# Attention rows kept as 17 rows per head: four loads per group in place of five

## The chip, the cores and the metric

The kernel runs on one core of a Trainium2 chip. A time is the device time of one execution in microseconds (us); it is compared as a median of several executions. An execution under the hardware profiler gives the trace that is read below.

## What is computed

The reference runs four layers on 4096 rows (4 batches of 1024) of width 256. The change lies at the end of the first layer's attention and the beginning of the layer that follows it. Cut to that:

```python
# attention A: 16 heads of 16 dimensions, causal
attn = softmax(q @ k.T / 4)                  # per batch and head
out = concat_over_heads(attn @ v) @ Wo.T     # 4096 x 256
x = x + out
# then, in front of the experts (the routed layer)
h = layernorm(x)
t = h * rsqrt(mean(h * h) + 1e-5) * norm_scale
logits = t @ gate_w + gate_b                 # 8 experts, two are picked per row
x = x + h + weighted_expert_outputs(t)       # the experts follow in the next stages
```

The attention leaves, for every head, 16 unnormalised value sums and the sum of the weights; the division of the first by the last is done in the stage that is changed.

## The kernel before

The program is a row of stages on one core, each with an instruction stream written out for each engine and semaphores between them. The attention stage (`attend_a`) writes its results turned, that is with dimensions as rows and time as columns, to a buffer in device memory, `o_dram`: 16 units (a batch and four of its heads) of 128 rows by 1024 columns. A head has a block of 32 rows (`PAD`) there, of which the first 16 are values, the 17th is the sum of weights, and the others are not used. The last writes of it are issued by ScalarE (ACT) at line 598.

The stage that is changed, `out_rows`, goes over the 32 tiles of 128 rows of x. Two tiles make a group of 256 columns of `o_dram`, numbered q from 0 to 15. For each tile j it

1. turns the four units' results back into rows on TensorE (PE): `rows(j)`, four transposes of 68 by 128 at line 867, from the on-chip buffer `Ot` into `p_r`;
2. takes the reciprocals of the 16 sums (`inverse_sums`, line 968) and multiplies the 256 values by them (`attended`, line 976), both on VectorE (DVE);
3. turns that (`turn_out`, line 876), copies it on ACT (`out_turned`, line 928), multiplies by Wo (`multiply`, line 886) and adds x (`add`, line 983);
4. normalises it in two steps (lines 987 to 1013 on DVE, 942 on ACT), turns the result (`turn`, line 895) and takes the logits of the experts (`logits`, line 906).

These are software-pipelined by hand: PE's step j holds `rows(j)`, `turn_out(j - 1)`, `multiply(j - 2)`, `turn(j - 8)` and `logits(j - 9)`, in this order, and there are 42 steps.

`Ot` has 68 partitions and three slots of groups (`DEEP`). Its partitions are 64 values, 16 for each of the unit's four heads, and then the four sums. A group takes five DMAs: `load_values` issues one for each head h (line 811, 16 partitions by 4 units by 256 columns, 64 rows of 1 KB), and `load_sums` one for the four sums (line 814, 4 partitions by 4 units by 256 columns, 16 rows of 1 KB). Each of the three slots has a semaphore (`o_in`) that `rows` waits for at line 863, once with the count for five DMAs.

SyncE (SP) issues most of the stage's DMAs in one order: the values of heads 0 to 2 of group 0, `wo`, all of group 1, three small tables, and then in a loop: group i + 2, a quarter of an expert's second weights (`load_w2(i)`, line 829, 256 KB), and from the eighth pass on every other pass a store of four tiles of t and of four tiles of x (`store`, lines 835 and 841, 512 KB each; one more store of 128 KB at line 858). The load of group q waits until `rows` has read group q - 3. ACT issues the sums and head 3 of group 0 at its start, and nothing else in this stage.

In the attention stage three lines matter for reading the trace. `load_heads` loads keys at line 105 and queries at line 107; the queries' source is repeated with a leading dimension of n copies, n being 3, 2 or 1 (`Q_RUNS`), so that its outermost dimension is n and not the partitions:

```python
for c, r, n in runs:
    ...
    sp.dma_start(g["Qst"][c * DK:(c + n) * DK, s, :, :].rearrange("p h t -> p (h t)"),
                 q_part.broadcast_to([n, DK, HG * S])).then_inc(g["kq_in"], 16)
```

Of the kernel before, what the change touches and what calls it, by code (L numbers as in the profile page):

```python
# [9 lines left out]
ALU = mybir.AluOpType  # L10
# [3 lines left out]
P = 128  # L14
# [6 lines left out]
H, DK = 16, 16  # L21
HG = 4
# [735 lines left out]
def out_rows(nc, mem, g, o_dram, t_dram, acc):  # L758
# [3 lines left out]
    C = DK + 1  # L762
    DEEP = 3
    Ot = mem.sb("Ot", [HG * C, DEEP, HG, 2 * P])
    rec = mem.sb("rec", [P, 2, H])
    On = mem.sb("On", [P, 2, D])
# [8 lines left out]
    p_r = mem.ps("p_r", [P, 2, 512])  # L775
# [5 lines left out]
    o_in = [mem.sem(f"o_in{s}") for s in range(DEEP)]  # L781
    rows_done, rec_done, on_done, to_done, onT_done, px_done, x_done = (
        mem.sem(s) for s in ("rows_d", "rec_d", "on_d", "to_d", "onT_d", "px_d", "x_d"))
# [15 lines left out]
    def t_of(j):  # L799
        return g["R"][:, 8 + j % (T_GROUPS * GROUP), :]  # L800
# [4 lines left out]
    def turned_rows_of(q):  # L805
        b, at = 2 * q // QB, 2 * q % QB * P
        return o_dram[b * HG:(b + 1) * HG, :, at:at + 2 * P].rearrange("u (h c) t -> h c u t", c=PAD)

    def load_values(eng, q, heads):
        for h in heads:  # L810
            eng.dma_start(Ot[DK * h:DK * (h + 1), q % DEEP], turned_rows_of(q)[h, 0:DK]).then_inc(o_in[q % DEEP], 16)

    def load_sums(eng, q):
        eng.dma_start(Ot[DK * HG:C * HG, q % DEEP], turned_rows_of(q)[:, DK]).then_inc(o_in[q % DEEP], 16)

    with nc.Block(no_gpsimd_drain=True) as block:
        @block.sync
        def _(sp):
            def load(q):
                if q >= DEEP:  # L820
                    sp.wait_ge(rows_done, 2 * (q - DEEP) + 2)
                if q == NT // 2 - QB // 2:
                    sp.wait_ge(g["last_out"], 16 * U)
                load_values(sp, q, range(HG))
                load_sums(sp, q)

            def load_w2(i):
                e, k = i // 2, i % 2
                sp.dma_start(g["w2"][:, e, 2 * k:2 * k + 2, :], g["mlp2"][e, 2 * k * P:2 * (k + 1) * P, :]
                             .rearrange("(k p) n -> p k n", p=P)).then_inc(g["w_in"], 16)  # L830

            def store(c):
                rows = slice(GROUP * c * P, GROUP * (c + 1) * P)
                sp.wait_ge(t_done, GROUP * (c + 1))
                sp.dma_start(t_dram[rows, :].rearrange("(t p) d -> p t d", p=P),
                             g["R"][:, 8 + GROUP * (c % T_GROUPS):8 + GROUP * (c % T_GROUPS + 1), :]
                             ).then_inc(t_out[c % T_GROUPS], 16)
                if GROUP * (c + 1) > HELD:
                    return
                sp.wait_ge(added, GROUP * (c + 1))  # L840
                sp.dma_start(acc[rows, :].rearrange("(t p) d -> p t d", p=P),
                             g["X"][:, GROUP * c:GROUP * (c + 1), :]).then_inc(x_out, 16)

            load_values(sp, 0, (0, 1, 2))
            sp.dma_start(wo[:, :, :], g["WoT"].rearrange("(k p) n -> p k n", p=P)).then_inc(w_in, 16)
            load(1)
            sp.dma_start(srep[:, :], g["scale"].partition_broadcast(P)).then_inc(c_in, 16)
            sp.dma_start(gw[:, :, :], g["gate_w"].rearrange("(k p) e -> p k e", p=P)).then_inc(c_in, 16)
            sp.dma_start(g["gb"][:, :], g["gate_b"].partition_broadcast(P)).then_inc(c_in, 16)
            for j in range(0, STEPS + 4, 2):  # L850
                if j // 2 + 2 < NT // 2:
                    load(j // 2 + 2)
                if j // 2 < NT // 2:
                    load_w2(j // 2)
                if j >= 14 and j % 4 == 2 and (j - 14) // 4 < NT // GROUP:
                    store((j - 14) // 4)
                if j == 14:
                    sp.dma_start(acc[T:T + P, :], g["X"][:, 0, :]).then_inc(x_out, 16)

        @block.tensor  # L860
        def _(pe):
            def rows(j):
                pe.wait_ge(o_in[j // 2 % DEEP], 16 * (HG + 1) * (j // 2 // DEEP + 1))
                if j >= 2:
                    pe.wait_ge(on_done, j - 1)
                for u in range(HG):
                    mm = pe.transpose(p_r[:, j % 2, u * HG * C:(u + 1) * HG * C],
                                      Ot[:, j // 2 % DEEP, u, j % 2 * P:(j % 2 + 1) * P], g["ident"][0:HG * C, 0:HG * C])
                mm.then_inc(rows_done, 1)

            def turn_out(j):
                pe.wait_ge(on_done, j + 1)
                if j >= 1:
                    pe.wait_ge(onT_done, j)
                for k in range(KD):
                    mm = pe.transpose(p_o[:, k * P:(k + 1) * P], On[:, j % 2, k * P:(k + 1) * P], g["ident"][:, :])
                mm.then_inc(to_done, 1)

            def multiply(j):
                pe.wait_ge(onT_done, j + 1)  # L880
                if j == 0:
                    pe.wait_ge(w_in, 16)
                if j >= 2:
                    pe.wait_ge(x_done, j - 1)
                for k in range(KD):
                    mm = pe.matmul(p_x[:, j % 2, 0:D], OnT[:, j % 2, k * P:(k + 1) * P], wo[:, k, :],
                                   start=(k == 0), stop=(k == KD - 1))
                mm.then_inc(px_done, 1)

            def turn(j):  # L890
                pe.wait_ge(t_done, j + 1)
                if j >= 2:
                    pe.wait_ge(tT_done, j - 1)
                for k in range(KD):
                    mm = pe.transpose(p_t[:, j % 2, k * P:(k + 1) * P], t_of(j)[:, k * P:(k + 1) * P], g["ident"][:, :])
                mm.then_inc(tp_done, 1)

            def logits(j):
                if j < NT - 2:
                    pe.wait_ge(tT_done, j + 1)  # L900
                else:
                    pe.wait_ge(tT_last, j - (NT - 2) + 1)
                if j == 0:
                    pe.wait_ge(c_in, 48)
                for k in range(KD):
                    mm = pe.matmul(p_l[:, E * j:E * (j + 1)], tT[:, j % 2, k * P:(k + 1) * P], gw[:, k, :],
                                   start=(k == 0), stop=(k == KD - 1), skip_group_check=True)
                mm.then_inc(l_done, 1)

            for j in range(STEPS):  # L910
                if j < NT:
                    rows(j)
                if 0 <= j - 1 < NT:
                    turn_out(j - 1)
                if 0 <= j - 2 < NT:
                    multiply(j - 2)
                if 0 <= j - 8 < NT:
                    turn(j - 8)
                if 0 <= j - 9 < NT:
                    logits(j - 9)  # L920

        @block.scalar
        def _(act):
# [24 lines left out]
                    act.wait_ge(l_done, j - 1)  # L948
                act.copy(tT[:, j % 2, :], p_t[:, j % 2, 0:D]).then_inc(tT_done, 1)

            load_sums(act, 0)
            load_values(act, 0, (3,))
            for j in range(STEPS):
                if 0 <= j - 9 < NT - 2:
                    turned(j - 9)
# [8 lines left out]
        def _(dve):  # L964
            def inverse_sums(j):
                dve.wait_ge(rows_done, j + 1)
                rows = p_r[:, j % 2, 0:H * C].rearrange("p (u c) -> p u c", u=HG)
                dve.reciprocal(rec[:, j % 2, :].rearrange("p (u h) -> p u h", u=HG), rows[:, :, HG * DK:HG * C]
                               ).then_inc(rec_done, 1)

            def attended(j):
                dve.wait_ge(rec_done, j + 1)
                if j >= 2:
                    dve.wait_ge(to_done, j - 1)
                rows = p_r[:, j % 2, 0:H * C].rearrange("p (u c) -> p u c", u=HG)
                dve.tensor_tensor(On[:, j % 2, :].rearrange("p (u h d) -> p u h d", u=HG, d=DK),
                                  rows[:, :, 0:HG * DK].rearrange("p u (h d) -> p u h d", d=DK),
                                  rec[:, j % 2, :].rearrange("p (u h) -> p u h", u=HG).unsqueeze(3).to_broadcast([P, HG, HG, DK]),
                                  ALU.mult).then_inc(on_done, 1)

            def add(j):
                dve.wait_ge(px_done, j + 1)
# [1203 lines left out]
def program(nc, a, out):  # L2186
# [6 lines left out]
    with ExitStack() as whole:  # L2193
# [41 lines left out]
        with ExitStack() as span:  # L2235
            g["p_l"] = Mem(nc, span).ps("p_logits1", [P, 512])
            phase(out_rows, "a3_", o_dram, t_dram, x_dram)
            phase(rank, "r1_", t_dram, w_dram, x_dram)
# [45 lines left out]
```

## Time and profile before

| | us |
|---|---|
| median of three runs | 1738.96 (1737.72 to 1739.15) |
| the profiled execution's own time | 1737.67 |
| its span, first to last instruction | 1735.9 |
| the changed stage, first load issued to last matmul | 565 to 644 |

The page of the profile lists busy time per engine, the span in slices, the DMA queues, and the groups of instructions by line. The queues are named there: q1 is SP's, q10 is ACT's. "DMA share" in a view by stretches is the mean busy share of the core's 16 DMA engines. A DMA is carried out as packets; in this stage a packet is a row of 1 KB, and a completion is told by packets of 4 bytes, which the view of the queues counts among its packets. The granted clock (PEclk) is the share of TensorE's full clock that it was given. The landing of most DMAs of this stage is not told by the trace, but the wait of PE for them is.

### The profile page before, as it was taken

Reading aid. Unit: us, or ns where it says so; the run is one execution under the profiler, and the core shown is the slowest. Engines: PE = TensorE matmul, PEld = TensorE weight load, DVE = VectorE, ACT = ScalarE, POOL = GpSimd, SP = SyncE. Lnnn points to the kernel's source line nnn. Section 1 sums busy time; section 2 is a strip of 40 time slices with the busy share of each in tenths; the row PEclk is TensorE's granted clock in tenths of the full one; section 3 lists DMA queues with packets and bytes.
Section 4 is the critical chain, followed back from the end, with each engine's and each line's share of the span. In section 5 each row is a group of like instructions: output and inputs, shape, how many; then the busy total and the mean of one; then the engine's idle time right before and its main releaser. Section 6 shows DMA issues by size and latency. Waiting matters only on the chain. (4 is left out here: it accounts for less than half of the span.)

```text
span 1735.9 us, 35902 instructions
## 1 busy us (share of the span) xinstructions
PE 1622.0 (93%) x11174; PEld 1196.2 (69%) x11175; DVE 1269.2 (73%) x2641; ACT 1046.3 (60%) x1845; POOL 796.7 (46%) x776
## 2 busy tenths in 40 slices
PE   8989999999998886999999997899965999999998
PEld 4544444444443775999999997445445999999997
DVE  5688888888882786777777775478876777777775
ACT  4436777677777455666666663557564666666663
POOL 4541211112122223666666663325642666666664
PEclk9999999999999886999999999899965999999999
DMA  5755445353531763223322223201121222233222
GB/s 164 190 148 116 114 116 126 96 136 101 129 97 50 180 210 92 47 47 49 48 48 47 47 46 63 79 1 49 49 93 49 45 47 48 48 48 49 48 45 37
DMA packets 102667, 140.85 MB, mean 81 GB/s; under 512 B 18160, under 2 KB 86768, under 8 KB 99504
## 3 DMA queue, kind: packets, MB, share of 16 engines
q1 hardware_dynamic: 65266, 90.53, 19.8%
q0 software_dynamic: 31808, 37.32, 13.6%
q10 hardware_dynamic: 5502, 11.88, 2.0%
q8 instruction: 45, 0.74, 0.2%
q14 instruction: 46, 0.38, 0.1%
HBM read 74.21 MB, written 56.69 MB: 75 GB/s over the span
## 5 line engine op out<-in xcount | busy, mean ns | idle before, releaser
L633 DVE TENSOR_REDUCE mx<-a_p_sn 128x2 f32<-128x256 f32 (+1 forms) x600 | 333.4, 626 | 60.7 <-PE a_p_sn L670 50.9
L607 ACT ACTIVATE a_Pt<-a_p_st 128x512 f32<-128x512 f32 (+2 forms) x606 | 294.0, 592 | 123.7 <-PE a_p_st L689 123.4
L1446 ACT COPY R<-values_then_w 128x1024 f32 x280 | 279.1, 1044 | 28.1 <-issue 22.2
L1395 PE MATMUL e_p_g<-e_tT,R 128*128 128x128 f32 x2272 | 280.6, 277 | 0.9 <-ACT e_tT L1438 0.9
L1395 PE MATMUL e_p_l<-e_tT,R 128*128 128x128 f32 x2272 | 277.2, 275 | 0.0
L1407 PE MATMUL e_p_y<-w,e_hid 128*128 x1136 | 269.4, 380 | 5.8 <-DVE e_hid L1513 5.8
L1395 PEld LDWEIGHTS e_p_g<-e_tT,R 128*128 128x128 f32 x2272 | 268.3, 194 | 1.8 <-ACT e_tT L1438 1.7
L1395 PEld LDWEIGHTS e_p_l<-e_tT,R 128*128 128x128 f32 x2272 | 265.7, 192 | 0.1
L584 POOL TENSOR_SCALAR_AFFINE_SELECT a_Pt<-a_Pt 128x512 f32<-128x512 f32 x128 | 81.4, 637 | 356.6 <-ACT a_Pt L607 356.6
L1407 PEld LDWEIGHTS e_p_y<-w,e_hid 128*128 128x128 f32 x1136 | 205.1, 191 | 28.2 <-issue 6.2
L670 PE MATMUL a_p_sn<-Kst,Qst 96*128 96x128 bf16 (+1 forms) x720 | 220.1, 332 | 1.9 <-PEq L161 1.8
L689 PE MATMUL a_p_st<-Qst,Kst 99*128 99x512 bf16 (+2 forms) x744 | 205.5, 329 | 6.2 <-DMA Qst<-a_mT 3.4
L1296 POOL DMA_INDIRECT xs<-t_rows,token x142 | 154.6, 1089 | 86.7 <-DVE token L1229 42.2
L1467 ACT ACTIVATE e_sig<-e_glu 128x512 f32<-128x512 f32 x142 | 89.4, 630 | 155.9 <-DVE e_glu L1499 155.8
L1497 DVE TENSOR_TENSOR e_glu<-e_p_g,b 128x512 f32<-128x512 f32 x142 | 98.1, 691 | 108.4 <-PE e_p_g L1395 108.2
L1302 POOL DMA_INDIRECT wt<-pick_weights,pick x142 | 149.0, 1050 | 43.3 <-issue 43.3
L1364 POOL DMA_INDIRECT out<-e_y,result x71 | 115.0, 1620 | 94.2 <-ACT e_y L1454 91.3
L1364 POOL DMA_INDIRECT x_rows<-e_y,result x71 | 115.0, 1620 | 93.6 <-ACT e_y L1454 90.8
L1503 DVE TENSOR_TENSOR e_lin<-e_p_l,b 128x512 f32<-128x512 f32 x142 | 98.2, 691 | 77.7 <-PE e_p_l L1395 77.7
L1454 ACT ACTIVATE e_y<-e_yb,wt 128x256 f32<-128x256 f32 x142 | 72.2, 508 | 128.4 <-DVE e_yb L1480 128.4
L704 PE MATMUL a_p_o<-a_Pt,a_Vst 128*32 128x512 f32 (+3 forms) x1536 | 137.4, 490 | 0.7 <-POOL a_Pt L584 0.7
L670 PEld LDWEIGHTS a_p_sn<-Kst,Qst 96*128 96x128 bf16 x720 | 69.9, 98 | 83.3 <-DVE mx L633 34.4
(232 smaller groups left out, 2383.4 us busy)
## 6 DMA issues: line engine op xcount, KB each, us to landing
qk_parts<-a_part SPq DMA_DIRECT2D x64, 192.0 KB, 3.2
a_Vst<-values_then_w SPq DMA_DIRECT2D x16, 512.0 KB, 18.3
values_then_w<-in_mlp SPq DMA_DIRECT2D x16, 512.0 KB, 4.6
t_rows<-R SPq DMA_DIRECT2D x16, 512.0 KB, 3.2
Kst<-qk_parts SPq DMA_DIRECT2D x14, 384.0 KB
Qst<-qk_parts SPq DMA_DIRECT2D x14, 384.0 KB
o_rows<-a_OT ACTq DMA_DIRECT2D x16, 256.0 KB, 2.0
o_rows<-xs ACTq DMA_DIRECT2D x16, 256.0 KB, 8.2
```

The costliest lines, as they stand in the source:

```text
L607: act.activation(weights(kb, slice(h, h + n), a, b), key_scores(u, i)[:, 0:n * (b - a)].rearrange("p (n w) -> p n w", n=n), ACT.Exp, scale ...
L633: dve.tensor_reduce(mx[:, hs[0]:hs[-1] + 1, place], p_sn[:, (s + k) % RING, 0:w * len(hs)].rearrange("p (h w) -> p h w", w=w), AX.X, ALU.m ...
L670: mm = pe.matmul(out, Qst[0:ROWS, s, h, qb * P:(qb + 1) * P], Kst[0:ROWS, s, h, k0:k0 + kw], start=True, stop=True, skip_group_check=True)
L689: mm = pe.matmul(key_scores(u, i)[:, j * (b - a):(j + 1) * (b - a)], Kst[0:ROWS + MROWS, s, h0 + j, kb * P:(kb + 1) * P], Qst[0:ROWS + MRO ...
L704: mm = pe.matmul(p_o[PAD * h:PAD * (h + 1), c, a:512], Vst[:, s, kb, PAD * h:PAD * (h + 1)], weights(kb, h, 512 * c + a, 512 * (c + 1)), s ...
L1296: pool.indirect_dma_start(out=g["xs"][:, j % 2, :], out_offset=None, in_=t_dram, in_offset=bass.IndirectOffsetOnAxis(ap=g["token"][:, j:j ...
L1302: pool.indirect_dma_start(out=g["wt"][:, j:j + 1], out_offset=None, in_=w_dram, in_offset=bass.IndirectOffsetOnAxis(ap=g["pick"][:, j:j + ...
L1364: pool.indirect_dma_start(out=acc, out_offset=bass.IndirectOffsetOnAxis(ap=g["result"][:, j:j + 1], axis=0), in_=y[:, j % 2, :], in_offset ...
L1395: mm = pe.matmul(bank[:, s, c * P:(c + 1) * P], copied[:, s, k, at:at + P], tT[:, s, k * P:(k + 1) * P], start=(k == 0), stop=(k == KD - 1))
L1407: mm = pe.matmul(p_y[:, s, 0:D], hid[:, s, k * P:(k + 1) * P], g["w2"][:, bass.ds(e, 1), k, :].rearrange("p a n -> p (a n)"), start=(k == ...
L1446: act.copy(copied[:, s, :, cols], g["w1"][:, bass.ds(e, 1), :, cols].rearrange("p a k n -> p (a k) n")).then_inc(copied_done, 1)
L1503: dve.tensor_tensor(columns(lin), columns(p_l), bias(1), ALU.add).then_inc(l_read, 1)
```

## The change

The on-chip buffer's partitions are ordered by head: 17 partitions for each of the four heads, its 16 values and then its sum. One DMA loads a head's 17 partitions (17 by 4 units by 256 columns, 68 rows of 1 KB), and so a group takes four DMAs. The counts of the wait, and the patterns by which the two DVE instructions read the turned rows, follow. Of groups 0 and 1, SP issues the loads of heads 0 and 1, and ACT those of heads 2 and 3. The bytes loaded are the same.

```diff
-    def load_values(eng, q, heads):
+    def load_heads_of(eng, q, heads):
         for h in heads:
-            eng.dma_start(Ot[DK * h:DK * (h + 1), q % DEEP], turned_rows_of(q)[h, 0:DK]).then_inc(o_in[q % DEEP], 16)
-
-    def load_sums(eng, q):
-        eng.dma_start(Ot[DK * HG:C * HG, q % DEEP], turned_rows_of(q)[:, DK]).then_inc(o_in[q % DEEP], 16)
+            eng.dma_start(Ot[C * h:C * (h + 1), q % DEEP], turned_rows_of(q)[h, 0:C]).then_inc(o_in[q % DEEP], 16)
...
-                load_values(sp, q, range(HG))
-                load_sums(sp, q)
+                load_heads_of(sp, q, range(HG))
...
-            load_values(sp, 0, (0, 1, 2))
+            load_heads_of(sp, 0, (0, 1))
             sp.dma_start(wo[:, :, :], g["WoT"].rearrange("(k p) n -> p k n", p=P)).then_inc(w_in, 16)
-            load(1)
+            load_heads_of(sp, 1, (0, 1))
...
-                pe.wait_ge(o_in[j // 2 % DEEP], 16 * (HG + 1) * (j // 2 // DEEP + 1))
+                pe.wait_ge(o_in[j // 2 % DEEP], 16 * HG * (j // 2 // DEEP + 1))
...
-            load_sums(act, 0)
-            load_values(act, 0, (3,))
+            load_heads_of(act, 0, (2, 3))
+            load_heads_of(act, 1, (2, 3))
...
-                rows = p_r[:, j % 2, 0:H * C].rearrange("p (u c) -> p u c", u=HG)
-                dve.reciprocal(rec[:, j % 2, :].rearrange("p (u h) -> p u h", u=HG), rows[:, :, HG * DK:HG * C]
-                               ).then_inc(rec_done, 1)
+                rows = p_r[:, j % 2, 0:H * C].rearrange("p (h c) -> p h c", c=C)
+                dve.reciprocal(rec[:, j % 2, :].unsqueeze(2), rows[:, :, DK:C]).then_inc(rec_done, 1)
...
-                dve.tensor_tensor(On[:, j % 2, :].rearrange("p (u h d) -> p u h d", u=HG, d=DK),
-                                  rows[:, :, 0:HG * DK].rearrange("p u (h d) -> p u h d", d=DK),
-                                  rec[:, j % 2, :].rearrange("p (u h) -> p u h", u=HG).unsqueeze(3).to_broadcast([P, HG, HG, DK]),
-                                  ALU.mult).then_inc(on_done, 1)
+                dve.tensor_tensor(On[:, j % 2, :].rearrange("p (h d) -> p h d", d=DK), rows[:, :, 0:DK],
+                                  rec[:, j % 2, :].unsqueeze(2).to_broadcast([P, H, DK]), ALU.mult).then_inc(on_done, 1)
```

## Rows read from the trace of the kernel before

**Rows 1.** Stretches of the changed stage: busy time of each engine, clock, DMA.
```profile
core 0: us, PE busy (x) PEld busy (x) DVE busy (x) ACT busy (x) POOL busy (x), PEclk, DMA share, GB/s
565.00:569.20 4.20, 0.05 (x1) 0.05 (x1) 0.00 (x0) 0.00 (x0) 0.00 (x0) 0.53 0.66 202
569.20:640.00 70.80, 66.89 (x492) 57.99 (x493) 59.57 (x214) 42.27 (x109) 19.60 (x27) 0.93 0.83 219
...
569.00:574.00 5.00, 4.20 (x20) 3.34 (x21) 1.95 (x6) 0.75 (x2) 0.00 (x0) 0.50 0.46 127
600.00:627.00 27.00, 27.00 (x219) 23.99 (x218) 24.90 (x90) 18.03 (x47) 9.56 (x14) 1.00 0.85 259
```

**Rows 2.** Who waited for whom, 565 to 640 us: total, times, longest.
```profile
PE a_p_r L867 <- DMA a_Ot<-o_rows: 7.6, 4, 5.7
```

**Rows 3.** Timeline of PE: start, us, line, how many; the last groups and the end.
```profile
625.49 0.45 PE L867 MATMUL a_p_r<-ident,a_Ot 68*128 68x68 f32 x4
627.45 0.44 PE L867 MATMUL a_p_r<-ident,a_Ot 68*128 68x68 f32 x4
627.95 1.03 PE L886 MATMUL a_p_x<-a_wo,a_OnT 128*128 128x256 f32 x4
629.51 0.44 PE L867 MATMUL a_p_r<-ident,a_Ot 68*128 68x68 f32 x4
634.14 0.43 PE L895 MATMUL a_p_t<-ident,R 128*128 128x128 f32 x2
```

**Rows 4.** Timeline at the stage's start: some lines of SP, PE and ACT.
```profile
564.99 1.73 SPq L811 DMA_DIRECT2D a_Ot<-o_rows  x3
...
569.15 1.17 PE L867 MATMUL a_p_r<-ident,a_Ot 68*128 68x68 f32 x8 [5.69 <-DMA a_Ot<-o_rows]
571.40 0.37 ACT L928 COPY a_OnT<-a_p_o 128x256 f32<-128x256 f32 x1 [7.28 <-PE a_p_o L876]
572.59 1.92 PE L886 MATMUL a_p_x<-a_wo,a_OnT 128*128 128x256 f32 x4
```

**Rows 5.** The loads' issues: count, duration ns min/median/max, first and last start.
```profile
L811 SPq DMA_DIRECT2D a_Ot<-o_rows x63: 302/428/1680, 565.0 to 621.0; - x63
L811 ACTq DMA_DIRECT2D a_Ot<-o_rows x1: 395/395/395, 565.3 to 565.3; - x1
...
L814 SPq DMA_DIRECT2D a_Ot<-o_rows x15: 332/332/343, 569.2 to 621.5; - x15
```

**Rows 6.** DMA queues, 565.9 to 568.5 us: packets, MB, share of 16 engines.
```profile
q10 hardware_dynamic: 100, 0.08, 14.4%
```

**Rows 7.** A query load of three copies: its issue, and queues 94.1 to 97 us.
```profile
89.47 0.72 ACTq L107 DMA_DIRECT2D Qst<-qk_parts  x1
...
q10 hardware_dynamic: 22, 0.18, 19.7%
```

**Rows 8.** A query load of two copies: its issue, and queues 109.6 to 113.4 us.
```profile
105.89 0.64 ACTq L107 DMA_DIRECT2D Qst<-qk_parts  x1
...
DMA packets 25, 0.20 MB, mean 54 GB/s; under 512 B 0, under 2 KB 0, under 8 KB 0
q10 hardware_dynamic: 25, 0.20, 12.7%
```

**Rows 9.** Query loads of three and two copies together: issues, and queues 174 to 179 us.
```profile
158.66 0.79 SPq L107 DMA_DIRECT2D Qst<-qk_parts  x1
159.96 0.67 SPq L107 DMA_DIRECT2D Qst<-qk_parts  x1
...
DMA packets 58, 0.30 MB, mean 60 GB/s; under 512 B 9, under 2 KB 9, under 8 KB 31
q1 hardware_dynamic: 49, 0.29, 13.7%
```

**Rows 10.** Queues 637 to 642 us: a store of t alone.
```profile
q1 hardware_dynamic: 528, 0.52, 30.4%
```

**Rows 11.** Queues 0.7 to 7 us; ACT's q10 holds one load of 256 KB.
```profile
q10 hardware_dynamic: 272, 0.26, 12.5%
```

**Rows 12.** Queues 565.9 to 640 us, the changed stage.
```profile
q1 hardware_dynamic: 17532, 15.93, 80.7%
```

**Rows 13.** Instructions by line, 565 to 640 us: count, busy us, mean ns.
```profile
L976 DVE TENSOR_TENSOR a_On<-a_p_r,a_rec 128x256 f32<-128x256 f32 x32 | 13.4, 417 | 0.3
L968 DVE RECIPROCAL a_rec<-a_p_r 128x16 f32<-128x16 f32 x32 | 7.8, 245 | 34.5 <-PE a_p_r L867 34.5
```

More of the change, by code:

```diff
@@ L974, in attended @@
                     dve.wait_ge(to_done, j - 1)
-                rows = p_r[:, j % 2, 0:H * C].rearrange("p (u c) -> p u c", u=HG)
-                dve.tensor_tensor(On[:, j % 2, :].rearrange("p (u h d) -> p u h d", u=HG, d=DK),
-                                  rows[:, :, 0:HG * DK].rearrange("p u (h d) -> p u h d", d=DK),
-                                  rec[:, j % 2, :].rearrange("p (u h) -> p u h", u=HG).unsqueeze(3).to_broadcast([P, HG, HG, DK]),
-                                  ALU.mult).then_inc(on_done, 1)
+                rows = p_r[:, j % 2, 0:H * C].rearrange("p (h c) -> p h c", c=C)
+                dve.tensor_tensor(On[:, j % 2, :].rearrange("p (h d) -> p h d", d=DK), rows[:, :, 0:DK],
+                                  rec[:, j % 2, :].unsqueeze(2).to_broadcast([P, H, DK]), ALU.mult).then_inc(on_done, 1)
             def add(j):
```

## The prediction

> **What bounds the kernel now.** I read the changed stage by stretches first [rows 1]: the reader should see that in its steady part, 600 to 627 us, TensorE (PE) is busy for 27.00 of 27.00 us at a granted clock of 1.00, that is at the upper level of 2.4 GHz, while VectorE (DVE) and ScalarE (ACT) have slack. So the stage is PE's, and a group of two tiles takes 629.51 - 625.49 = 4.02 us [rows 3]. Then the waits [rows 2]: PE waits for the loads of `Ot` four times, 7.6 us in all, and one of these, 5.7 us, is the wait for group 0 at the stage's start [rows 4]. After that the loads cost 1.9 us in the whole stage. That is all that faster loads can win. What slower loads can lose is not bounded like that: a group must land every 4.02 us, three groups deep.
>
> **The loads, and how many DMA engines carry one.** The bytes are the same: before, 4 x 64 + 16 = 272 rows of 1 KB per group, after, 4 x 68 = 272. What changes is the outermost dimension of the transfers, from 16 and 4 partitions to 17. The trace shows that a transfer isn't always carried by all 16 engines. Between 565.9 and 568.5 us ACT's queue holds exactly one load of 16 partitions and the load of the four sums; it has 100 packets, 80 of them the rows of 1 KB, and so 20 completion packets [rows 6]. A transfer of 128 partitions leaves 16 of these (528 packets for 512 rows [rows 10]). So 16 + 4: the four-partition load ran on four engines. The query loads at line 107 show it in time: with two copies outermost, 12.7% of 16 engines are busy, which is 2.0 engines, and they move 54 GB/s, 27 GB/s each [rows 8]; with three copies 19.7%, which is 3.2 [rows 7]. In each of these the outermost dimension was cut into equal shares, one for each engine: 2, 3, 4, and sixteen shares of 16 or 128. Seventeen partitions have no equal shares but one share of 17, or 17 shares of one, and no transfer here had more than 16. I take one engine. The rows leave one other reading open, sixteen unequal shares (a rival, below).
>
> The Trainium skill speaks to this directly ("DMA: Bandwidth & Descriptors", section "Why a DMA increments its semaphore by 16 and not by 1"): a DMA is given the largest number of engines, up to 16, that divides the slowest dimension of both sides, and 127 partitions are among its examples of one engine. By that rule the loads of 17 run on one engine each, and the unequal shares of the rival don't occur. The trace agrees for 2, 3 and 4; no run here has shown a prime above 16 yet.
>
> **Do the four loads share that engine?** SyncE (SP) issued a query load of three copies at 158.66 us and one of two copies at 159.96 us [rows 9]: 384 KB over three engines and 256 KB over two are 128 KB for each engine, at 27 GB/s 4.9 us. On five different engines both would have ended before 170 us. Between 174 and 179 us 27 packets of 8 KB still run (58 less the 31 that are smaller), with 13.7% of 16 engines busy, 2.2 engines [rows 9]. So they queue on the same few engines. I take all loads of 17 on one engine, those that ACT issues too; for these no row says so, and if they had another engine only groups 0 and 1 would gain, some 13 us (half of each, 272 KB, at the price below).
>
> **The price of a KB on one engine.** From three rows. One load of 256 KB on ACT's queue: 12.5% of 16 engines over 6.3 us is 12.6 us for 256 KB, 49.2 ns each [rows 11]. A store of 512 KB alone: 30.4% of 80 us is 24.3 us, 47.5 ns [rows 10]. The whole stage now, with all engines crowded: 80.7% of 16 x 74.1 us is 957 us for 15.93 MB (15,557 KB), 61.5 ns [rows 12]. Packets of 8 KB are the lower end: 27 GB/s, 37.9 ns per KB [rows 8]. I take 49.2, of the same kind: a load of 1 KB rows with little beside it.
>
> **The sum.** The engine must carry, before group 15 has landed: 16 x 272 = 4352 KB of rows, and a sixteenth of everything that SP issues ahead of group 15's load: `wo` 16 KB, the scale table 8, thirteen quarters of w2 at 16 each (208), three pairs of stores at 64 (192), the single store at line 858 (8). Together 4784 KB x 49.2 ns = 235.4 us. The first load is issued at 565.0; I give it 1 us to begin (0 to 4.2, the time in which a whole group lands now [rows 1]). So PE can begin group 15 at 566 + 235.4 = 801.4 us, against 627.45 us now [rows 3]: 174 us later. The engine doesn't run dry: load q waits for group q - 3, and two groups (26.8 us of its work) are queued behind that. A group takes it some 15 us, so PE, DVE (59.57 us of work in 70.80 [rows 1]) and ACT all wait for it, and everything else of the stage is hidden under it.
>
> Behind group 15 the same steps follow as now. PE, however, will have worked for two tiles in every 15 us. At the stage's start, after waiting, it was granted 0.50 (1.2 GHz) [rows 1], and its four matmuls by Wo took 1.92 us [rows 4] against 1.03 at full clock [rows 3]. The steps from 627.45 to 634.14 us, 6.7 us [rows 3], would grow by up to 0.86 of that, 5.8 us; ACT and DVE steps hide some. I add 4 (0 to 8).
>
> Together 174 + 4 = 178 us on the profiled execution's 1737.67 us, which lies 1.3 us below the median of the runs: 1915.7, say 1916 us.
>
> **The other edits, under that cover.** The fifteen sums loads that leave SP (332 ns each [rows 5]) free 5 us of its issuing, and nobody waits for that. ACT issues four loads where it issued two; two more of about 0.4 us [rows 5], in front of its first copy, for which it idles 7.28 us now [rows 4]. If the queue takes no more rows, ACT and SP stand at the issue; behind ACT's wait its first copy, behind SP's the quarters of w2 and the stores, which are needed only when the stage is over, and the one engine is busy all the same. The transposes keep their number and 68 partitions. DVE's two reads of the turned rows have the same 16 runs of 16 values, now 17 apart: I take no change of 417 and 245 ns [rows 13]; nothing excludes a little less; at the other end, double, it is 32 x 0.66 = 21 us, hidden in the 174. Without that cover DVE's slack of 70.8 - 59.6 = 11.2 us [rows 1] hides the first half, and 10 us would be left over.
>
> **Rivals.**
> *It works as it reads* (not slower): each load is cut into sixteen shares, unequal by one row. It decides at the point where no engine gets more than a group's period, 4.02 us / 49.2 ns = 82 of the 272 KB; then PE is the bound again and only waits can go. SP's issues for group 0 end one load of 0.43 us and part of another earlier (three took 1.73 us [rows 4]), some 0.8 us, and of the later 1.9 us all can go [rows 2]: 0.8 to 2.7 us, I say 2, 1735.7 us. For it: nothing in the rows forbids unequal shares. Against it: no transfer in the rows shows one.
> *One engine for each load, but four different ones*: 68 x 49.2 ns = 3.3 us for each load side by side, 13.4 engine-us per 4.02 us, which 16 engines carry. Only group 0 is later, by about 1 us: 1738.7 us. Against it speaks the queueing of the two query loads [rows 9].
>
> **How the numbers follow.** One shared engine 0.86, sixteen shares 0.09, different engines 0.04, and 0.01 for a slowdown by something else. A measurement of this kernel can tell about 0.2% (3.5 us) from no change. The first is far slower; the second mostly lies within it, with 0.02 for faster; the third within. So faster 0.02, same 0.11, slower 0.87. The range is the likeliest case's: at 37.9 ns a KB 181.3 us, 120 us later, 1858; at 61.5 ns 294.2 us, 233 later, and with 8 for the clock 1978. It leaves out the two rivals (0.13) and some 0.05 of the likeliest.
>
> **What would show it.** Right: in the queue view a load of 17 leaves one completion packet, so a group four instead of 68; in the stage the DMA share falls to about a sixteenth plus what w2 and the stores take; PE waits for `Ot` about 10 us before each group, some 170 us in all; groups come 13 to 15 us apart; loads of w2 land late; PE's clock is low in the stage; DVE's two instructions keep their means. Wrong: a DMA share as now and groups 4 us apart (sixteen shares, or different engines); groups about 13 us apart but the stage's end earlier than the sum (price per KB nearer 38); or a period over 18 us (one engine slower by itself than the crowded rows).

## The result: 1900.8 us against 1738.4 us

| | kernel before | changed kernel |
|---|---|---|
| median | 1738.38 us (1737.72 to 1739.15) | 1900.76 us (1899.35 to 1902.78) |
| profiled execution, time and span | 1737.67, 1735.9 | 1899.35, 1897.6 |

The ratio is 1.0935 (95% interval 1.0917 to 1.0953): 162 us slower. A ratio here, and in the experiments, is taken over all of the runs and is not the quotient of the two medians, from which it can differ by 0.1%. All of the loss lies in the changed stage. From the first load's issue to the last matmul it took 644.14 - 564.99 = 79.15 us before, and takes 806.36 - 565.63 = 240.73 us now, 161.6 more; what lies ahead of it and behind it is as long as it was.

The first view is that of the changed kernel by stretches, with the columns of [rows 1]: the wait for group 0, the groups up to group 15, the tail, and a piece from the middle.

```profile
core 0: us, PE busy (x) PEld busy (x) DVE busy (x) ACT busy (x) POOL busy (x), PEclk, DMA share, GB/s
565.60:581.70 16.10, 0.00 (x0) 0.00 (x0) 0.00 (x0) 0.00 (x0) 0.00 (x0) 0.52 0.16 52
581.70:785.70 204.00, 94.03 (x418) 80.06 (x418) 53.37 (x184) 34.20 (x87) 16.68 (x23) 0.58 0.20 62
785.70:806.40 20.70, 18.70 (x94) 16.71 (x94) 10.69 (x34) 9.22 (x24) 2.90 (x4) 0.66 0.47 165
600.00:690.00 90.00, 42.09 (x188) 35.72 (x189) 24.12 (x84) 15.91 (x40) 7.26 (x10) 0.60 0.14 42
```

Up to group 15 no engine is busy for half of the time, and in the piece from the middle the DMA share is 0.14 where it was 0.85 [rows 1]. So nothing that the page calls an engine bounds this part of the stage, and neither do all 16 DMA engines together. The waits of PE and the times at which it begins a group say what does; two tiles make a group, and only its first tile waits. The first row of the times is ScalarE's issue of its four loads, at the stage's start.

```profile
PE a_p_r L863 <- DMA a_Ot<-o_rows: 127.3, 16, 17.6
```

```profile
565.63 12.81 ACTq L811 DMA_DIRECT2D a_Ot<-o_rows  x4
...
581.74 1.17 PE L863 MATMUL a_p_r<-ident,a_Ot 68*128 68x68 f32 x8 [17.64 <-DMA a_Ot<-o_rows]
...
606.27 0.72 PE L863 MATMUL a_p_r<-ident,a_Ot 68*128 68x68 f32 x4 [8.01 <-DMA a_Ot<-o_rows]
...
619.49 0.71 PE L863 MATMUL a_p_r<-ident,a_Ot 68*128 68x68 f32 x4 [8.20 <-DMA a_Ot<-o_rows]
...
632.81 0.72 PE L863 MATMUL a_p_r<-ident,a_Ot 68*128 68x68 f32 x4 [8.08 <-DMA a_Ot<-o_rows]
...
785.76 0.72 PE L863 MATMUL a_p_r<-ident,a_Ot 68*128 68x68 f32 x4 [5.81 <-DMA a_Ot<-o_rows]
...
804.61 1.75 PE L902 MATMUL p_logits<-a_gw,a_tT 128*128 128x8 f32 x8
```

Before, PE waited four times, 7.6 us in all [rows 2], and began a group every 4.02 us [rows 3]; now it waits for all 16 groups, and the three in the middle of these rows come 13.2 and 13.3 us apart. The queue view of two such groups shows what the DMA engines do meanwhile: 40 slices of 0.66 us, first their busy tenths, then GB/s.

```profile
DMA  0000000000006600000000000000000673000000
GB/s 23 23 23 23 22 23 23 36 23 23 22 32 192 203 25 23 23 23 22 23 23 23 23 22 23 23 23 23 22 23 23 87 230 111 20 22 23 23 23 23
DMA packets 1097, 1.09 MB, mean 41 GB/s; under 512 B 40, under 2 KB 1096, under 8 KB 1096
```

The flat 22 to 23 GB/s is what the reader is to see. It never falls to zero, so the queue never runs dry, and it never rises while the loads of `Ot` are all that runs. The two humps are quarters of w2, moved at some 200 GB/s; the 40 small packets in this view are the 16 completions of each and one for each of eight loads of 17. In kind the plateau is like [rows 8], where two engines moved 54 GB/s in packets of 8 KB. A piece of it without w2, 616 to 625 us, gives the number of engines and the price:

```profile
DMA packets 204, 0.21 MB, mean 23 GB/s; under 512 B 3, under 2 KB 204, under 8 KB 204
q1 hardware_dynamic: 204, 0.21, 6.8%
```

The share of 6.8% of 16 engines is 1.09 engines, and the three loads that ended in this piece left one completion packet each: one engine. It moved 201 rows of 1 KB in 9 us, 22.9 GB/s or 44.8 ns for each KB.

How many engines finished these loads is told by the packets of the whole execution, before and after:

```profile
DMA packets 102667, 140.85 MB, mean 81 GB/s; under 512 B 18160, under 2 KB 86768, under 8 KB 99504
```

```profile
DMA packets 101643, 140.85 MB, mean 74 GB/s; under 512 B 17136, under 2 KB 85744, under 8 KB 98480
```

The bytes are the same, and the small packets are fewer by 1024 = 16 groups x (68 - 4): a group's five loads left 4 x 16 + 4 completions, its four loads leave one each.

The issuing queues stand still in front of the full engine. SyncE's issues, with the columns start, duration, line and count, are no longer 0.4 us each [rows 5]:

```profile
569.77 7.59 SPq L811 DMA_DIRECT2D a_Ot<-o_rows  x2
...
584.16 12.91 SPq L811 DMA_DIRECT2D a_Ot<-o_rows  x4
597.12 3.18 SPq L825 DMA_DIRECT2D w<-in_mlp  x1
600.34 10.06 SPq L811 DMA_DIRECT2D a_Ot<-o_rows  x4
```

ScalarE's four took 12.81 us together (the first row of the times above).

### The profile page after: what moved, and what is told of

The parts are those of the page before. It is cut to its first block and busy times, and to the rows that moved or that the text cites. A ratio compares the mean times of both kernels' runs of the same rounds, so it can differ in the third digit from the quotient of the medians.

```text
span 1897.6 us, 35886 instructions
## 1 busy us (share of the span) xinstructions
PE 1665.9 (88%) x11174; PEld 1231.4 (65%) x11175; DVE 1271.5 (67%) x2641; ACT 1046.5 (55%) x1845; POOL 797.9 (42%) x776
## 2 busy tenths in 40 slices
DMA packets 101643, 140.85 MB, mean 74 GB/s; under 512 B 17136, under 2 KB 85744, under 8 KB 98480
## 5 line engine op out<-in xcount | busy, mean ns | idle before, releaser
L863 PE MATMUL a_p_r<-ident,a_Ot 68*128 68x68 f32 x128 | 21.5, 322 | 127.3 <-DMA a_Ot<-o_rows 127.3
```

## The experiments

The theory: a load of 17 partitions is carried by one DMA engine, all of them by the same one, and the stage takes as long as that engine needs for its KB. The rivals: the new layout itself is slow (placing rows 17 apart, or VectorE's reads); the split start over two queues does harm; a load of 17 is slow by itself, with each load on an engine of its own. Each ratio is against runs of the kernel before that were taken beside the experiment; their median was 1737.51 us for 18 rows, the old loads, the split start and the 32 rows, 1740.27 for 19 rows, the fifth load and the one and two heads, 1739.55 for the last two.

### Eighteen rows in place of seventeen

```diff
-    C = DK + 1
+    C = 18
...
-                dve.reciprocal(rec[:, j % 2, :].unsqueeze(2), rows[:, :, DK:C]).then_inc(rec_done, 1)
+                dve.reciprocal(rec[:, j % 2, :].unsqueeze(2), rows[:, :, DK:DK + 1]).then_inc(rec_done, 1)
```

> The changed kernel with 18 rows per head in place of 17 (the 18th row is never read), so 72 partitions, and four loads per group as in the change. Theory (the engines of a load are the largest number up to 16 that divides its partitions): nine engines per load, 32 KB for each engine and group, 1.5 us at 45.8 ns per KB, hidden; 1736 to 1740 us, nine completion packets per load. Rival (powers of two alone): two engines, 144 KB each and group, (2304 + 432) x 45.8 ns = 125 us until group 15 has landed, about 1805 us. Rival (anything that is not a multiple of 16, above 16, gets one engine): (4608 + 432) x 45.8 ns = 231 us, about 1912 us.

Measured 1736.70 us against 1737.51, ratio 1.0005 (0.9996 to 1.0015). One more row for each head, and so more bytes, and the whole loss of 162 us is gone. The page's count of packets, and PE's starts of three tiles, which are 2.0 us apart again:

```profile
DMA packets 102411, 141.11 MB, mean 81 GB/s; under 512 B 17648, under 2 KB 86512, under 8 KB 99248
```

```profile
614.77 0.45 PE L863 MATMUL a_p_r<-ident,a_Ot 72*128 72x72 f32 x4
616.73 0.45 PE L863 MATMUL a_p_r<-ident,a_Ot 72*128 72x72 f32 x4
618.79 0.45 PE L863 MATMUL a_p_r<-ident,a_Ot 72*128 72x72 f32 x4
```

Small packets rose by 17648 - 17136 = 512 against the changed kernel, that is 64 loads x (9 - 1): nine engines for each. Eighteen is no power of two and no multiple of 16, so both rivals of this run fall with it: what counts is the largest divisor up to 16, which for 18 is nine.

### Nineteen rows

The same edit with `C = 19`.

> The changed kernel with 19 rows per head in place of 17 (two are never read), four loads per group. Theory (19 has no divisor up to 16 but 1): one engine again, 304 KB per group, 16 x 32 KB more than with 17, 512 x 45.8 ns = 23 us more, about 1924 us. Rival (17 is slow for another reason, the sum's partition or the number of rows being odd by one): about 1737 us as with 18 rows.

Measured 1920.22 us, ratio 1.1035 (1.1002 to 1.1067), 4 us under the expected 1924. Nineteen is back on one engine, and dearer than 17 by its two rows. By the stage alone it is 262.93 us against 240.73, 22.2 more where 23 were expected, and the small packets are those of the changed kernel (17137 against 17136), one completion for each load. So the loss comes and goes with the divisors of the number of rows and not with the number of bytes or the place of the sum.

### The new layout with the old loads

```diff
-            eng.dma_start(Ot[C * h:C * (h + 1), q % DEEP], turned_rows_of(q)[h, 0:C]).then_inc(o_in[q % DEEP], 16)
+            eng.dma_start(Ot[C * h:C * h + DK, q % DEEP], turned_rows_of(q)[h, 0:DK]).then_inc(o_in[q % DEEP], 16)
+
+    def load_sums(eng, q):
+        eng.dma_start(Ot[DK:HG * C:C, q % DEEP], turned_rows_of(q)[:, DK]).then_inc(o_in[q % DEEP], 16)
...
```

> The changed layout of 17 rows per head and its DVE reads are kept, and so is the start that is split over two queues; only the loads are put back to five per group: four of 16 partitions and one of the four sums, which lie 17 partitions apart. Theory (one DMA engine carries every load of 17): the whole loss goes, and PE's first waits shrink by 0.8 to 2.7 us against the kernel before, so about 1736.5 us, groups 4.0 us apart, 68 completion packets per group. Rival (the layout costs: scattered partitions, or DVE's reads of runs 17 apart): the loss stays in part; 1746 us if DVE's two instructions double, up to 1900 us if the placing of the rows on chip is what slows the transfers.

Measured 1739.80 us, ratio 1.0011 (1.0002 to 1.0021). The layout is cleared: with loads of 16 and 4 the loss is gone but for 0.1%, and VectorE's two instructions at the new pattern take what they took [rows 13]:

```profile
L977 DVE TENSOR_TENSOR a_On<-a_p_r,a_rec 128x256 f32<-128x256 f32 x32 | 13.4, 419 | 0.3
L970 DVE RECIPROCAL a_rec<-a_p_r 128x16 f32<-128x16 f32 x32 | 7.9, 246 | 38.3 <-PE a_p_r L867 38.2
```

The 0.8 to 2.7 us that I expected of the earlier start didn't come: the stage took 647.01 + 1.75 - 568.52 = 80.24 us, against 79.15 before.

### The split start alone

The kernel before, with this edit:

```diff
-            load_values(sp, 0, (0, 1, 2))
+            load_values(sp, 0, (0, 1))
...
-            load(1)
+            load_values(sp, 1, (0, 1))
...
-            load_values(act, 0, (3,))
+            load_values(act, 0, (2, 3))
+            load_values(act, 1, (2, 3))
+            load_sums(act, 1)
```

> The kernel before, with the third part of the change alone: of groups 0 and 1 SyncE issues the values of heads 0 and 1, ScalarE the sums and heads 2 and 3. Theory: PE's first wait ends 0.8 us earlier and the later waits lose up to 1.9 us, 1736 to 1737.6 us. Rival (the transfers of the two queues share the same engines and issuing is not what group 0 waits for): no change, 1738.4 us, PE's first wait 5.7 us as before.

Measured 1739.07 us, ratio 1.0014 (1.0003 to 1.0025): nothing won, if anything 0.1% lost. PE's first waits in it:

```profile
566.21 0.95 SPq L811 DMA_DIRECT2D a_Ot<-o_rows  x2
...
570.84 1.17 PE L867 MATMUL a_p_r<-ident,a_Ot 68*128 68x68 f32 x8 [6.16 <-DMA a_Ot<-o_rows]
574.46 0.71 PE L867 MATMUL a_p_r<-ident,a_Ot 68*128 68x68 f32 x4 [1.41 <-DMA a_Ot<-o_rows]
```

Group 0 begins 4.63 us behind its first issue; before it was 569.15 - 564.99 = 4.16 [rows 4]. The issuing did end earlier, and the data didn't come earlier; group 1 came later, 8.25 us behind the first issue where it was 6.67.

### A fifth load of seventeen

```diff
-    Ot = mem.sb("Ot", [HG * C, DEEP, HG, 2 * P])
+    Ot = mem.sb("Ot", [(HG + 1) * C, DEEP, HG, 2 * P])
...
+    def load_once_more(eng, q):
+        eng.dma_start(Ot[C * HG:C * (HG + 1), q % DEEP], turned_rows_of(q)[0, 0:C]).then_inc(o_in[q % DEEP], 16)
...
```

> The changed kernel with a fifth load of 17 per group, head 0 once more, into 17 partitions that nobody reads; PE's wait counts it. Theory (one engine carries all of them, 45.8 ns per KB as in the changed kernel): 16 x 68 KB x 45.8 ns = 50 us more, about 1951 us, groups 3.1 us further apart. Rival (each load has an engine for itself and something else is slow): 0 to 3 us more, about 1902 us.

Measured 1948.03 us, ratio 1.1195 (1.1139 to 1.1250): 47 us above the changed kernel (45 when each is set against the kernel before that ran beside it), 50 were expected, and 0 to 3 by the rival. Two groups begin as follows:

```profile
616.79 0.72 PE L869 MATMUL a_p_r<-ident,a_Ot 68*128 68x68 f32 x4 [10.81 <-DMA a_Ot<-o_rows]
...
632.89 0.72 PE L869 MATMUL a_p_r<-ident,a_Ot 68*128 68x68 f32 x4 [10.66 <-DMA a_Ot<-o_rows]
```

They are 16.1 us apart: a fifth load beside four doesn't run beside them, it queues behind them.

### Two heads, and one head, by seventeen

In the changed layout, `n` is 17 for the heads named and 16 for the others, whose sums come by one more load:

```diff
+            n = C if h < 2 else DK
+            eng.dma_start(Ot[C * h:C * h + n, q % DEEP], turned_rows_of(q)[h, 0:n]).then_inc(o_in[q % DEEP], 16)
...
+        eng.dma_start(Ot[2 * C + DK:HG * C:C, q % DEEP], turned_rows_of(q)[2:HG, DK]).then_inc(o_in[q % DEEP], 16)
...
```

> The changed layout; heads 0 and 1 are loaded by 17 partitions, heads 2 and 3 by 16 partitions, and their two sums by a load of 2 partitions. Theory (cost goes with the KB on the one engine): 136 + 8 + 8 KB per group for the busiest engine, 16 x 152 + 432 = 2864 KB x 45.8 ns = 131 us, group 15 at about 698 us in place of 627, about 1810 us. Rival (a load of 17 is slow by itself and all four run side by side): as in the changed kernel, about 1900 us.

> The changed layout; head 0 alone is loaded by 17 partitions, heads 1 to 3 by 16, and their three sums by a load of 3 partitions. Theory: 68 + 12 + 4 = 84 KB per group and 27 of other transfers, 111 KB x 45.8 ns = 5.1 us against PE's 4.02 us per group, so a little over the point from which it decides: 1776 KB x 45.8 ns = 81 us, group 15 at about 648 us in place of 627, about 1759 us. Rival (a load of 17 is slow by itself): about 1900 us; rival (a single load per group is hidden): about 1738 us.

Measured 1820.85 us (ratio 1.0464, 1.0433 to 1.0494) and 1774.76 us (1.0199, 1.0156 to 1.0242). Both lie between the ends, in the order of their KB, and neither rival holds; but they are 11 and 16 us above what I expected. (In the first text the two sums count 8 KB for the busiest engine; shared by two engines they are 4. The small packets, 512 and 768 more than in the changed kernel but for one, are those of 36 and 52 completions a group: the loads of two and three partitions leave two and three.) With one head alone PE waits for 11 of the 16 groups:

```profile
PE a_p_r L868 <- DMA a_Ot<-o_rows: 26.8, 11, 9.1
```

So even a single load of 17 per group is past the point from which it decides. The five runs on one line, with the mean distance of groups between the third and the ninth, ahead of the stores, and the KB of the busiest engine in a group, a sixteenth of w2 among it:

| loads of one engine per group | KB | us apart | ns per KB |
|---|---|---|---|
| one of 17 | 100 | 5.2 | 52 |
| two of 17 | 164 | 8.1 | 50 |
| four of 17 | 288 | 13.2 | 46 |
| four of 19 | 320 | 14.6 | 46 |
| five of 17 | 356 | 16.2 | 45 |

The distance goes with the KB, at a price that rises from 45 to 52 ns where the engine has more short loads among the long ones. In [rows 12], with short loads only and all engines crowded, the price was 61.5. Whether the beginnings of transfers or the other engines' traffic make it was not told apart.

The price is not all of the 11 and 16 us. With two heads group 15 begins 139.5 us behind the first issue, where 133 were expected, and the tail behind it takes 20.1 us, where it took 16.7 before. With one head the engine had carried its 1412 KB up to group 12, counted as in the prediction's sum, at 52.0 ns, 8.7 us more than at 45.8. The last three groups no longer wait for a load: PE itself paces them, at the lower of its two levels, and in a stretch of them it is busy without a pause:

```profile
642.00:660.00 18.00, 18.00 (x78) 15.67 (x78) 8.81 (x31) 6.22 (x17) 3.73 (x6) 0.50 0.71 221
```

A tile takes 3.76 us there, so a group takes 7.5 us, where PE needs 4.02 at full clock [rows 3] and the DMA engine 5.2. From group 12 to group 15 it took 21.2 us, 4.5 more than 364 KB at 45.8 ns. PE had waited 3.98 and 2.70 us for loads just before, for groups 10 and 12. Near the point from which the loads decide, PE's lower clock behind its waits is thus a part of the loss. (The kernel before, too, was 1.9 us slower beside these two runs than beside the changed kernel.)

### All 32 rows of each head in one load

```diff
-    C = DK + 1
+    C = 32
...
-            eng.dma_start(Ot[C * h:C * (h + 1), q % DEEP], turned_rows_of(q)[h, 0:C]).then_inc(o_in[q % DEEP], 16)
+        eng.dma_start(Ot[:, q % DEEP], o_dram[b * HG:(b + 1) * HG, :, at:at + 2 * P].rearrange("u p t -> p u t")).then_inc(o_in[q % DEEP], 16)
...
```

> The changed kernel with all 32 rows of a head's block loaded, so that a group is one DMA of 128 partitions, twice the bytes (512 KB); PE turns 128 partitions in place of 68. Theory: sixteen engines, 32 KB each and group, 1.6 to 2.0 us per group, hidden; but PE is the bound, and its four transposes per tile write 128 columns in place of 68: 0.44 us for four now, about 0.75 if each takes what a transpose of 128 columns takes (0.39 us for two), so 32 x 0.3 = 10 us more, less 2 us of waits: about 1746 us. Rival (transposes cost the same whatever their columns, one issue per group frees the queue): 1735 to 1737 us.

Measured 1741.16 us, ratio 1.0023 (1.0014 to 1.0033). Twice the bytes on 16 engines are hidden; what is paid for is PE, whose four transposes take more columns:

```profile
615.72 0.64 PE L864 MATMUL a_p_r<-ident,a_Ot 128*128 128x128 f32 x4
617.86 0.63 PE L864 MATMUL a_p_r<-ident,a_Ot 128*128 128x128 f32 x4
```

0.64 us where they took 0.44 [rows 3], and a tile every 2.14 us in place of 2.0; I had expected 0.75 us and twice the loss.

### The same loads from GpSimd's queue

All loads of 17 issued by GpSimd, none by SyncE and ScalarE; six groups ahead of its other work of the stage, the sums of x, and then a group in front of every second sum:

```diff
-                load_heads_of(sp, q, range(HG))
...
+                load_heads_of(pool, q, range(HG))
```

> The changed kernel with its loads of 17 issued by GpSimd, on its own queue, in place of SyncE's and ScalarE's; group q waits as before for group q - 3. Theory A (the one engine belongs to the shape of the load, whatever the queue): groups 12 to 13 us apart, 1880 to 1900 us. Theory B (that queue gives each load another engine, or all sixteen): the loads run side by side, groups 4 us apart, only the start later by GpSimd's issuing, some 1 us for each of four loads: 1740 to 1745 us. In both the bytes are those of the changed kernel.

Measured 1778.72 us, ratio 1.0231 (1.0207 to 1.0255): between the two, so each expectation missed. The view of the line shows GpSimd's own price, 1.06 us for an issue, 4.2 for a group:

```profile
L811 POOL DMA_DIRECT2D a_Ot<-o_rows x64: 1057/1060/1352, 563.7 to 660.0; - x64
```

```profile
PE a_p_r L852 <- DMA a_Ot<-o_rows: 34.8, 6, 18.8
```

Groups are 3 to 9 us apart, so this queue doesn't put them all on one engine as the other two do. Two costs can be read. PE waits 34.8 us in place of 7.6 [rows 2], 18.8 of them for group 0. And behind two of these waits (4.30 and 2.54 us) PE runs at the lower level for some 15 us each time, with hardly a pause:

```profile
625.00:640.00 15.00, 15.00 (x66) 13.13 (x66) 7.72 (x27) 5.35 (x14) 12.09 (x13) 0.50 0.81 157
```

Two groups take 15 us there, where two take 8 at full clock. Whether the sums of x, which share GpSimd with the issues, delayed loads was not tested, and how the queue shares such a load stays open.

### Eighteen rows with the old order of issue

The 18 rows, with group 0 issued as before the change (SyncE heads 0 to 2, ScalarE head 3) and group 1 by SyncE alone.

> 18 rows per head (nine engines for each load) and the order of issue of the kernel before: of group 0 SyncE issues heads 0 to 2 and ScalarE head 3, and group 1 is SyncE's alone. Theory (the split over two queues made groups 0 and 1 land later, 4.6 and 7.6 us behind the first issue against 4.2 and 6.7 before): the stage from first issue to last matmul takes 77.5 to 78.5 us in place of 78.5, about 1736 us. Rival (the split start is not what delays them): 78.5 us again, 1737 us.

Measured 1740.12 us against 1739.55, ratio 1.0006 (0.9995 to 1.0017), and the stage takes 643.55 + 1.75 - 566.90 = 78.40 us where 18 rows with the split start took 639.26 + 1.75 - 562.52 = 78.49. So the rival holds: the split neither helps nor harms there. With the two ratios above that is all that can be said of it: no gain, and at most 0.25% of loss. No version tried beats the kernel before by more than a measurement can tell.

## Why the prediction was right, step by step

**One engine for a load.** Right, and shown three ways: the 1024 completions fewer, the plateau of 22.9 GB/s at a share of 1.09 engines, and 17, 18 and 19 rows with one, nine and one engine. The rule that I cited from the Trainium skill ("DMA: Bandwidth & Descriptors", section "Why a DMA increments its semaphore by 16 and not by 1") holds for every number tried here on the queues of SyncE and ScalarE: 2, 3, 4, 16, 17, 18, 19. The rival of sixteen unequal shares is gone.

**All on the same engine, ScalarE's too.** Right. Four loads on four engines would have landed some 3 us after they began (68 KB at 45.8 ns each); PE began group 0 at 581.74 us, 16.1 us behind the first issue, with half of its loads from ScalarE, and the fifth load added 3 us to every group.

**The price.** This is the term that was mis-sized. I took 49.2 ns for each KB, from a load that I called one with little beside it [rows 11]; that reading was wrong, as SP's queue was at 63.5% of the 16 engines in the same stretch. Group 15 began at 785.76 us, so the engine carried its 4784 KB in 785.76 - 566.63 = 219.1 us, 45.8 ns each. That is under the 47.5 of the store [rows 10], the lower of the two near rows. 3.4 ns x 4784 KB are 16.3 us, and the profiled execution lies 16.7 us under the predicted 1916.

Where the size came from can be seen in the stretch from 616 to 625 us. Read as I read [rows 10] and [rows 11], by the share of 16 engines, it gives 6.8% of 144 us for 201 KB, 48.7 ns each, hardly less than the 49.2; by the time that passed it is 44.8. One engine's packets add up to 6.8%, which is more than a sixteenth (6.25%). So the step that was off is likely that I took a sum of packet times for the time that the engine needs.

**The start and the tail.** I gave 1 us for the beginning. The 45.8 ns rest on it, so the sum closes with it by construction. Between groups 2 and 15, where no beginning counts, 3944 KB took 179.5 us, 45.5 ns each; at that price 2.5 us are left for the beginning, within the 0 to 4.2 that I gave. For the tail behind group 15 I added 4 us to a clock that would be low. It took 804.61 + 1.75 - 785.76 = 20.6 us; before, with the last matmul of the stage in this row,

```profile
642.39 1.75 PE L906 MATMUL p_logits<-a_gw,a_tT 128*128 128x8 f32 x8
```

it was 642.39 + 1.75 - 627.45 = 16.7 us: 3.9 more. The granted clock was 0.58 from group 0 to group 15, nearly at its lower level, after PE had stood waiting in front of each group.

**What I said would show it.** From group 2 on the groups are 13.0 to 16.2 us apart, 13.8 on the mean; the three that come later than 15 us are those with a pair of stores issued ahead of them, whose 64 KB are 2.9 us at 45.8 ns. PE's waits are mostly 8 us each and 127 in all, where I said 10 and 170: PE's own work for two tiles was 5 us at the lower clock, and 7.7 once `turn` and `logits` were part of it, which takes from the waits and not from the period. VectorE's two instructions kept their means within some 4% (419 and 256 ns against 417 and 245). Of my signs of being wrong, one showed in part: the stage ended some 16 us ahead of the sum, at a price between my 49.2 and the 37.9 of [rows 8]. The queues stand, as said, and nobody pays for it, because what is behind them is needed after the stage.

**The rival "it works as it reads"** was wrong in its size as well: its 0.8 to 2.7 us for an earlier start didn't come in the three runs that had the start without a load on one engine; the stage was 80.24 and 80.32 us with loads of 16 and 4, and with 18 rows it was the same with the old start. Issuing was not what group 0 waited for.

## What to carry to other kernels

Before merging two transfers, look at the outermost dimension of the result: 17 partitions in one load ran on one DMA engine where separate loads of 16 and of 4 ran on 16 and on four, and one junk row more (18) brought nine engines back. Fewer transfers are worth nothing where the wait is for data and not for issuing. In a profile a transfer on few engines shows as a low, flat GB/s with one queue never empty, and as missing completion packets; its cost is its KB on the busiest engine times that engine's price, against the period of the work that it feeds. That period is not fixed: behind waits of a few us PE needed 7.5 us for a group in place of 4.02, for 15 us and more without another wait.

## What the runs showed of the hardware that I had not expected

That the issuing queue itself could wait ahead of a full engine the prediction allowed for; the size I had not foreseen. SyncE's median issue of these loads grew from 428 [rows 5] to 2892 ns, and a quarter of w2, which leaves 16 completions, took 3.18 us to issue behind them.

```profile
L811 SPq DMA_DIRECT2D a_Ot<-o_rows x60: 264/2892/6192, 565.6 to 773.5; - x60
```

The stages ahead of the changed one end between 561 and 569 us in the traces of these kernels, although nothing in them differs. Where a change is worth a few us, the stage's own length (79.15 us before, 78.49 with 18 rows, 80.24 and 80.32 in the two runs with loads of 16 and 4 and the split start) says more than the whole time of one execution.
